# Histogram words on VectorE moved from the sort's stages into its turns, and constants moved ahead of the first edge work

### What is the reference?

```
deg  = segment_sum(1, dst) + 1                       # in-degree with the self-loop
norm = rsqrt(deg)[src] * rsqrt(deg)[dst]
g = relu(segment_sum((x @ W1)[src] * norm, dst) + b1)
g = segment_sum((g @ W2)[src] * norm, dst) + b2
x = concat([user_emb[user_idx], g[context_idx].reshape(512, 96)], axis=1)   # 512 x 128
y = x @ fc_W + fc_b                                                        # 512 x 6250
```

### What was edited?

The histogram's schedule on DVE gets two parts. Sixteen units (two batches) are spread over the first 20 stages. The other 80 units are spread evenly over turns 0 to 14, and none stands between later stages. ACT's `words_by` is unchanged. `late_constants` loses its wait and its scaling of `W2b`, and is called `block_constants` (21 instructions); it and `glue_matrices` (15 instructions, unchanged) are now called ahead of the wait for the destination indices. What stays at turn 15 is the wait for the weights, the scaling of `W2b`, and `clamp_indices`; nothing but histogram words stays at turn 14.

```diff
+EARLY_UNITS, EARLY_BY = 2 * UNITS, 20
...
         def units_by(stages, turns):
-            return share_of(NBATCH * UNITS, 3, stages, turns)
+            early = min(EARLY_UNITS, -(-EARLY_UNITS * stages // EARLY_BY))
+            return early + -(-(NBATCH * UNITS - EARLY_UNITS) * min(turns, HIST_END + 1) // (HIST_END + 1))
...
-            def late_constants():
+            def block_constants():
                 V.tensor_scalar(identb[:], diff[:], 0.0, UNIT, ALU.is_equal, ALU.mult)
-                dve.wait_ge(weights_in, 16 * (2 * GC + 2))
-                V.tensor_scalar(W2b[:], W2b[:], 1 / UNIT, None, ALU.mult)
...
+            def glue_matrices():
...
+            block_constants()
+            glue_matrices()
             k0 = keys[0].bitcast(I32)
...
             def on_turn(step, cur, stages, turns):
                 histogram(units_by(stages, turns + 1))
-                if turns == HIST_END:
-                    late_constants()
                 if turns == HIST_END + 1:
-                    glue_matrices()
+                    dve.wait_ge(weights_in, 16 * (2 * GC + 2))
+                    V.tensor_scalar(W2b[:], W2b[:], 1 / UNIT, None, ALU.mult)
                     clamp_indices()
```

More of the change, by code:

```diff
@@ L772, in late_constants @@
                 V.tensor_tensor(low_key[:], low_key[:], unit_key[:], ALU.subtract).then_inc(low_set, 1)
+            def glue_matrices():
+                V.tensor_scalar(next_less[:], diff[:, 0:HIGH - 2], -1.0, None, ALU.is_equal)
+                V.tensor_scalar(row_i[:, 0:1], chan_i[:, 0:1], 3, 3, ALU.bitwise_and, ALU.logical_shift_left)
+                V.tensor_scalar(row_i[:, 1:2], chan_i[:, 0:1], 2, 7, ALU.arith_shift_right, ALU.bitwise_and)
+                link(V.tensor_scalar(row_i[:, 2:3], chan_i[:, 0:1], 96, None, ALU.bitwise_and))
+                link(V.tensor_tensor(row_f[:, 0:1], row_i[:, 0:1], row_i[:, 1:2], ALU.add))
+                link(V.tensor_scalar(row_f[:, 0:1], row_f[:, 0:1], -1.0, 15.5, ALU.mult, ALU.add))
+                link(V.tensor_scalar(row_f[:, 0:1], row_f[:, 0:1], sign[:, 5:6], 15.5, ALU.mult, ALU.add))
+                link(V.tensor_tensor(row_f[:, 1:2], row_f[:, 0:1], row_i[:, 2:3], ALU.add))
+                link(V.tensor_scalar(of_row[:], iota_lo[:], row_f[:, 1:2], None, ALU.subtract))
+                V.tensor_scalar(to_low[:, 1, :], of_row[:], 64.0, 0.25, ALU.is_equal, ALU.mult)
+                V.tensor_scalar(to_block[:, 0, :], of_row[:], -64.0, 0.25, ALU.is_equal, ALU.mult)
+                link(V.tensor_scalar(of_row[:], of_row[:], 0.0, 0.25, ALU.is_equal, ALU.mult))
+                V.tensor_scalar(to_low[:, 0, :], of_row[:], half2[:, 0:1], None, ALU.mult)
+                link(V.tensor_scalar(to_block[:, 1, :], of_row[:], half2[:, 1:2], None, ALU.mult))
+                link(V.tensor_tensor(next_less[:], ident[:, 0:HIGH - 2], next_less[:], ALU.subtract))
+            block_constants()
+            glue_matrices()
             k0 = keys[0].bitcast(I32)
@@ L840, in clamp_indices @@
                 dve.sem_inc(clamped, 1)
[L842 to L859, removed]
             def glue(part):
```

### Where does the old version spend its time?

How to read it: one execution, slowest core, us unless ns; L and a number is a source line. 1 busy time by engine, 2 the same in 40 slices (tenths; PEclk the granted TensorE clock), 3 DMA queues, 4 the chain that set the end, 5 groups by cost and what they waited for, 6 DMA issues and landing times.

```text
span 833.8 us, 21556 instructions
## 1 busy us (share of the span) xinstructions
PE 597.1 (72%) x9437; PEld 557.7 (67%) x9437; DVE 641.0 (77%) x1318; ACT 423.7 (51%) x800; POOL 154.9 (19%) x128
## 2 busy tenths in 40 slices
PE   0430665557467726217689999999999989998598
PEld 0330665557467715217589999999999989898343
DVE  6999889999989997986799999999998111111276
ACT  3396688898889411134557777777777400000000
POOL 0200000000000020057525555555500000000400
PEclk9995777888877965557989999999999999999699
DMA  7000000000000000031424444444400499948287
GB/s 118 2 1 0 1 2 1 1 1 2 0 2 1 2 3 1 0 68 43 150 94 182 181 179 182 179 177 183 158 31 3 177 427 355 350 159 311 37 311 289
DMA packets 28931, 90.96 MB, mean 109 GB/s; under 512 B 18891, under 2 KB 20864, under 8 KB 26016
## 3 DMA queue, kind: packets, MB, share of 16 engines
q1 hardware_dynamic: 16512, 74.71, 23.5%
q0 software_dynamic: 3648, 6.69, 3.7%
q10 hardware_dynamic: 8672, 8.13, 3.1%
HBM read 45.33 MB, written 44.18 MB: 107 GB/s over the span
## 4 chain that ended last, share of the span: by engine, by line
PE 50%; DVE 38%; issue 6%; ACT 3%; DMA 1%; another core or an unknown queue 0%; POOL 0%; SPq 0%; DVEq 0%; ACTq 0%; POOLq 0%
PE pp L1295 15%; PE pp L1312 12%; DVE arena L828 12%; DVE arena L829 11%; PE psY L1312 11%; PE pp L1427 5%; PE pp L1238 4%; DVE arena L815 2%; ACT arena L616 2%; DVE arena L1021 1%; DVE arena L1017 1%; DMA arena<-in_L_rec_edge_index_dram 1%; DVE arena L823 1%; DVE arena L824 1%; DVE arena L826 1%
## 5 line engine op out<-in xcount | busy, mean ns | idle before, releaser
L694 ACT CAST arena<-pp 128x512 uint16<-128x512 f32 x308 | 170.7, 580 | 93.7 <-PE pp L1295 81.1
L1295 PE MATMUL pp<-arena 128*128 128x128 fp8e4 x2401 | 192.8, 222 | 16.0 <-DVE arena L1021 12.7
L616 ACT ACTIVATE arena<-arena,neg_word 128x520 fp8e4<-128x520 bf16 (+1 forms) x300 | 187.9, 726 | 0.0
L1295 PEld LDWEIGHTS pp<-arena 128*128 128x128 fp8e4 x2401 | 152.3, 99 | 18.1 <-issue 17.6
L568 POOL DMA_INDIRECT arena<-ordered_keys,window x98 | 132.0, 1347 | 160.1 <-PE pp L1295 88.9
L1312 PE MATMUL psY<-arena 128*128 128x96 bf16 x2401 | 153.8, 207 | 4.5 <-issue 3.1
L1238 PE MATMUL pp<-ident,arena 128*128 128x128 f32 x226 | 48.0, 395 | 117.2 <-DVE arena L829 117.2
L1312 PEld LDWEIGHTS psY<-arena 128*128 128x128 fp8e4 x2401 | 124.5, 98 | 7.6 <-issue 6.0
L828 DVE TENSOR_TENSOR arena<-arena 128x832 f32<-128x832 f32 (+4 forms) x139 | 121.9, 877 | 3.3 <-ACT arena L639 1.2
L1238 PEld LDWEIGHTS pp<-ident,arena 128*128 128x128 f32 x226 | 41.4, 208 | 119.8 <-DVE arena L829 119.8
L829 DVE TENSOR_TENSOR arena<-arena 128x832 f32<-128x832 f32 (+4 forms) x139 | 121.5, 874 | 0.0
(11 more groups left out here) (187 smaller groups left out, 488.1 us busy)
## 6 DMA issues: line engine op xcount, KB each, us to landing
adjacency_spill<-arena SPq DMA_DIRECT2D x8, 3136.0 KB
arena<-adjacency_spill SPq DMA_DIRECT2D x8, 3136.0 KB, 12.7
out_dram<-arena SPq DMA_DIRECT2D x12, 512.0 KB, 3.5
out_dram<-arena ACTq DMA_DIRECT2D x8, 512.0 KB, 3.5
adjacency_spill<-arena SPq DMA_DIRECT2D x2, 1568.0 KB
arena<-adjacency_spill SPq DMA_DIRECT2D x2, 1568.0 KB, 8.1
arena<-in_L_rec_fc_W_dram SPq DMA_DIRECT2D x1, 3125.0 KB, 11.9
arena<-in_L_rec_fc_b_dram SPq DMA_DIRECT2D x1, 3125.0 KB, 12.2
```

The source lines that it names most:

```text
L616: ins = nc.scalar.activation(cols8[n % BUFS][:, 4 * u:4 * u + 4, 0:c1 - c0], high4[:, :, c0:c1], ACT.Sign, bias=neg_word[:, u:u + 1], satu ...
L694: nc.scalar.copy(adj16[g % SLOTS][:, m0 * P:m1 * P], bank(gp)[:, 0:(m1 - m0) * P]).then_inc(evicted, 1)
L1295: ins = MM(bank(gp)[:, (n - n0) // 2 * P:((n - n0) // 2 + 1) * P], src8[h][:, n - a, :], dst8[h][:, :, n - a, :], start=n % 2 == 0, stop=n ...
```

### How long did it take before?

| | us |
|---|---|
| median of 3 runs | 821.97 (820.05 to 822.17) |
| span of the profiled execution | 833.8 |
| DVE busy in it | 641.0 (77%) |
| PE busy in it | 597.1 (72%) |
| ACT busy in it | 423.7 (51%) |

### What was expected?

DVE was taken to bound the sort, except where a turn's copies come late. Moved words 8.3 us plus constants 3.6 made 11.9, rounded to 12.0, off 821.97: 810, own range 808 to 812.5, wider range 806 to 816.

### Did it help?

The kernel now needs 1.1% less time.

| | before, us | after, us | ratio, 95% interval |
|---|---|---|---|
| first measurement | 822.07 (4 runs) | 813.57 (812.97 to 814.68, 4 runs) | 0.9888 (0.9867 to 0.9909) |
| second, another session (c3 below) | 822.27 (17 runs) | 809.81 (807.96 to 812.63, 5 runs) | 0.9846 (0.9822 to 0.9869) |
| third, another session (c7 below) | 822.94 (9 runs) | 809.60 (807.17 to 814.94, 5 runs) | 0.9837 (0.9810 to 0.9864) |

The change makes the kernel faster by 1.1 to 1.6%. The prediction was 810.0 with a range of 806 to 816, a saving of 12.0 us. Measured were 8.5, 12.5 and 13.3 us in turn. The median of all 14 runs after is 811.75.

What follows compares the result with a forecast made beforehand.

Steps and rivals of the forecast that it cites:

- turn 14: words and constants: Sort, turn 14: four words fewer save 0.92 us, and moving the constants ahead of the edges saves 0.86.
- turn 15: Sort, turn 15: moving `glue_matrices` away saves 2.77 us; `W2b` and the clamping stay.
- The price of a word: DVE in the sort: a histogram word between two stages costs 0.23 us.
- The rival of 0.34: Sort: a word between stages was worth its whole 0.34 us, savings 12.3 instead of 8.3, time 806; chance 0.04.
- The room: Sort turns: first word's start to next stage's front, mostly 1.8 us or more; five words (1.70) fit except at turn 9.
- ACT takes the bound: Rival, sort turns: less ACT lead costs 1.8 us, shrunken rooms 3.7; 812 or 814, both 815.5; chance 0.18.
- no usable room: Rival, sort turns: DVE's waits hold no usable room, 44 words cost +4.8 us, time 823, no change; chance 0.04.
- The cap by ACT: ACT's step words and copies limit savings: 0 at turns 3 and 5, 0.11 us at 7, 0.67 at 11.
- The wait for `batch_used`: First words of batches 3 to 11 in turns: PE's count is late only for batch 3 at turn 1; cost 0.
- The port: Before turn 0: DVE's word beside POOL's iota is delayed by the shared port, charged 0.17 us.
- The clock: Rival, PE: a later clock rise behind the denser sort makes it slower, 832 at 32 pairs; chance 0.04.
- The same 477 us: From the sort's last stage to the end: time unchanged at 477 us, everything moving as one piece.

Runs made afterwards that it cites:

- c3: The full change measured again, no edit, second session, against the kernel before: 809.81 us, ratio 0.9846.
- c7: The full change measured a third time, no edit, against the kernel before: 809.60 us, ratio 0.9837.
- c5: c4 with 2, 2 and 1 of ACT's step words moved behind the copies of turns 1, 3 and 5: 807.26 us, ratio 0.9806 to the kernel before.
- c6: Full change with 2, 2 and 1 of ACT's step words moved behind the copies of turns 1, 3 and 5: 807.28 us, ratio 0.9812 to the kernel before.
- c4: Full change with its 80 turn words dealt out by each turn's room (four to seven per turn): 809.99 us, ratio 0.9846 to the kernel before.
- c0: The kernel before, unchanged, measured and profiled again: 822.1 us, ratio 1.0009.
- c1: Full change with the old schedule of histogram words, so only the constants moved: 818.84 us, ratio 0.9954 to the kernel before.
- c2: Kernel before with the new schedule of histogram words only, constants left at turns 14 and 15: 815.11 us, ratio 0.9913.

### Why was the prediction right?

By its own terms, stage starts of the first profiled executions, after less before, each with the arrival of the edges taken off:

| stretch or turn | predicted saving | measured |
|---|---|---|
| start to turn 1 | 0.29 | 0.36 |
| turns 2, 4, 8, 10: four words each | 0.92 each | 0.83, 0.86, 0.85, 0.86 |
| turn 3, turn 5 | 0, 0 | 0.00, -0.02 |
| turns 6 and 7 together | 1.03 | 1.07 |
| turn 9 | -0.02 | -0.07 |
| turn 11 | 0.67 | 0.64 |
| turns 12, 13 | 0.83, 0.92 | 0.78, 0.86 |
| turn 14: words and constants | 0.92 + 0.86 | 1.74 |
| turn 15 | 2.77 | 2.76 |
| sum to the mark | 11.9 | 11.5 |

- **The price of a word** (0.23 between stages) was right within 0.02: four of them gave 0.83 to 0.86, always a little less than the predicted 0.92. The rival of 0.34 would have shown 1.36.
- **The room** read from before held. Five words fit wherever they were said to, six stuck out at turns 6 and 9, and at turn 0 by the predicted 0.20, which turn 1 absorbed. The rivals "ACT takes the bound" and "no usable room" are out: ACT kept 1.37 to 2.12 us of lead before turns 2, 4, 6, 8 and 10, 0.43 at the least, before turn 14.
- **The cap by ACT** at turns 3, 5, 7 and 11 was right, and c5 and c6 show it from the other side: taking five of ACT's step words out of the way brings what DVE's words could not.
- **The wait for `batch_used`** came at turn 1 alone, as said, and cost nothing: the third word of the turn waits there, then the stage still waits for ACT.

```profile
93.62 1.11 DVE L836 TENSOR_SCALAR arena<-arena 128x520 int32<-128x520 int32 x3 [0.38 <-PE psY L1220]
95.70 0.75 DVE L844 SCALAR_TENSOR_TENSOR arena<-pp,sign,arena 128x512 f32<-128x512 f32 x1 [0.97 <-ACT arena L636]
```

- **The port.** The word beside POOL's iota was charged 0.17 and cost 0.04, so this small term was wrong. The overlap was as read: the word started at 35.37 and the iota ran to 33.26 + 2.29 = 35.55, so 0.18 were left. But the word lasted 0.46; had it been held to the iota's end and then taken its usual 0.42, it would have lasted 0.60. The Trainium skill's lock of a shared port pair ("SBUF — State Buffer", Terms) fits the long word at 32.64, which again lasted 0.95, beside POOL's memsets (30.57 to 33.30). It does not fit the word beside the iota, as far as POOL's rough spans tell. What sets the two apart no run here shows.
- **The clock.** The rise that would have had to come late did not: PE's granted clock after is back at 0.8 or 0.9 from slice 19 on (from 365 us), but for slice 38; before, slices 18 and 19 still had 0.5 and 0.7:

```profile
PEclk9996788878878855559899999999999999999699
```

- **Where it was less than right.** "The same 477 us" from the sort's last stage to the end took the rest of one profiled execution as typical. It was the longest of ten by 8. The sum stood apart from it, but the range of my forecast (808 to 812.5) allowed 2.1 us of scatter, and the first median fell outside it, at 813.57. By that time alone the rival "ACT and the copies take the bound more often" (812 to 815.5) would have looked right; only the stage starts in the table tell them apart. The rest alone varies by 5.4 between executions.

**What stays open** is what makes the rest vary. In c7 (rest 458.2) layer 2's sums, from the first to the last reduction of line 1101, take 107.2 us, in c4 (rest 452.8) 102.8, while the phase before differs by 1.1 and what follows by 0.2. That phase brings the adjacency tiles back from DRAM, and the DMA engines' share over 110 us of it is 0.80 in c4 and 0.81 in c7. No experiment separated the DMA's share from PE's. Whether the sooner end of the sort costs the rest a us or so can't be told: the rests of c0, c1 and c2 are 454.5, 453.9 and 454.8, those of the three full executions 455.4 to 458.2, but that of c4, whose sort ends as soon, is 452.8.

### What carries over to other kernels?

Where an engine waits for a round trip through two others, read the room of each wait from the timeline (first filler's start to the next dependent start) and fill it to that size with work that now stands between dependent instructions. Count what such work really costs in each place: here 0.22 between two dependent stages, nothing in a covered turn, 0.34 to 0.35 past the room. A neighbour's queue can own a wait; then the filler is free but brings nothing until the neighbour's order changes too, as ACT's did in c5. And read the base from several executions: one profile's span can be 12 us off while the phase one works on is right to 0.3 us (mark 367.36 against 367.61).

### What did the runs show of the hardware that was not expected?

- The transposes of turn 13, 12 of them, take 2.82 us in one execution and 2.06 in another of the same kernel, by PE's timelines (first execution after, then c7):

```profile
256.41 2.82 PE L1239 MATMUL pp<-ident,arena 128*128 128x128 f32 x12 [3.73 <-DVE arena L850]
```
```profile
256.44 2.06 PE L1239 MATMUL pp<-ident,arena 128*128 128x128 f32 x12 [3.36 <-DVE arena L850]
```

  The granted clock between 255 and 260 us was 0.66 in the first and 0.73 in the second (0.66 in c4 and 0.70 in c3, which took 2.82 and 2.47). Six of the ten profiled executions show 2.82 at this turn. It moves the sort's end by up to 0.6 us, as much as a rearrangement of a few words can bring.
- The chain that ended last went from PE 50%, DVE 38% to DVE 56%, PE 33%. Little of that is the change's. The kernel before, run again, has DVE 51%, PE 38%, and the full change in c7 DVE 49%, PE 40%. In the phases behind the sort both engines are nearly full, and the chain's shares there say which engine happened to come last, not which bounds (after, c0, c7):

```profile
DVE 56%; PE 33%; issue 6%; ACT 3%; DMA 1%; POOL 0%; SPq 0%; DVEq 0%; POOLq 0%
...
DVE 51%; PE 38%; issue 5%; ACT 3%; DMA 1%; POOL 0%; SPq 0%; DVEq 0%; POOLq 0%
...
DVE 49%; PE 40%; issue 5%; ACT 3%; DMA 1%; POOL 0%; SPq 0%; DVEq 0%; POOLq 0%
```
